# Expert outputs by halves, each waiting for its own buffer, in a graph and mixture-of-experts kernel

**Trace summary.** How to read it: one execution, slowest core, us unless ns; L and a number is a source line. 1 busy time by engine, 2 the same in 40 slices (tenths; PEclk the granted TensorE clock), 3 DMA queues, 4 the chain that set the end, 5 groups by cost and what they waited for, 6 DMA issues and landing times. The chain is left out here.

```text
span 1116.8 us, 31598 instructions
## 1 busy us (share of the span) xinstructions
PE 1033.0 (93%) x8904; PEld 921.4 (83%) x8904; DVE 775.5 (69%) x1951; ACT 729.2 (65%) x2358; POOL 641.9 (57%) x696
## 2 busy tenths in 40 slices
PE   4779999999999999999979999989999999999992
PEld 3557778778788778778768999989999999999992
DVE  5857777887887887887858754446756766666552
ACT  4777997998998989989966555533444544444420
POOL 4777777777777777777710455422445444444542
PEclk9969999999999999999988999989999999999997
DMA  6644444454454544555446333232424443432222
GB/s 203 221 149 140 139 137 145 146 160 143 153 155 141 155 151 144 155 152 152 139 145 232 95 95 95 61 124 71 111 48 119 91 114 77 119 74 56 44 43 24
DMA packets 86657, 137.22 MB, mean 123 GB/s; under 512 B 14894, under 2 KB 65390, under 8 KB 86448
## 3 DMA queue, kind: packets, MB, share of 16 engines
q0 software_dynamic: 31840, 67.39, 24.7%
q1 hardware_dynamic: 50816, 65.44, 17.5%
q10 hardware_dynamic: 3920, 3.41, 0.9%
HBM read 99.48 MB, written 30.95 MB: 117 GB/s over the span
## 5 line engine op out<-in xcount | busy, mean ns | idle before, releaser
L745 POOL DMA_INDIRECT x_wlo<-h_tab,src_sb x392 | 381.4, 973 | 120.4 <-issue 105.5
L776 ACT ACTIVATE hots<-hot,sh_all 128x64 f32<-128x64 f32 x1568 | 383.9, 336 | 1.4 <-DVE hot L895 1.4
L1102 PE MATMUL psY<-prod,hots 128*64 128x128 f32 x2352 | 281.5, 277 | 0.0
L1102 PEld LDWEIGHTS psY<-prod,hots 128*64 128x64 f32 x2352 | 258.0, 138 | 0.0
L1895 ACT ACTIVATE q_hf<-q_psA,x_b 128x256 f32<-128x256 f32 x232 | 110.2, 475 | 193.9 <-PE q_psA L1382 187.6
L1098 PE MATMUL psY<-prod,hots 128*64 128x256 f32 x784 | 222.1, 404 | 0.0
L1839 POOL DMA_INDIRECT out_rows<-q_ob,q_index x56 | 90.2, 1611 | 151.7 <-DMA out_rows<-q_ob,q_index 84.1
L1937 DVE CAST q_hhi<-q_hf 128x256 fp32r<-128x256 f32 x232 | 70.2, 303 | 115.2 <-ACT q_hf L1895 114.3
L1382 PE MATMUL q_psA<-q_xhi,x_whi 128*128 x464 | 132.0, 284 | 4.9 <-issue 4.9
L2029 PE MATMUL q_psB<-x_whi,q_hhi 128*128 128x256 f32 x464 | 134.7, 290 | 0.6 <-DVE q_ob L1958 0.3
L908 DVE TENSOR_TENSOR prod<-psW,x_wlo 128x768 f32<-128x768 f32 x98 | 93.8, 957 | 54.5 <-PE psW L1086 30.7
(11 more groups left out here) (249 smaller groups left out, 2215.4 us busy)
## 6 DMA issues: line engine op xcount, KB each, us to landing
x_raw<-in_w SPq DMA_DIRECT2D x18, 1024.0 KB, 5.7
x_wlo<-h_tab,src_sb POOLq DMA_INDIRECT x392
u_y<-y_sb SPq DMA_DIRECT2D x11, 512.0 KB
x_sb<-in_x SPq DMA_DIRECT2D x5, 640.0 KB, 5.9
h_tab<-x_raw ACTq DMA_DIRECT2D x5, 640.0 KB, 3.4
base_d<-s_sb SPq DMA_DIRECT2D x5, 640.0 KB, 3.7
cols_hi<-xT_d SPq DMA_DIRECT2D x5, 640.0 KB, 4.5
cols_lo<-xT_d SPq DMA_DIRECT2D x5, 640.0 KB, 5.4
```

The lines of the kernel that those rows point to most:

```text
L745: pool.indirect_dma_start(out=rows[t % RING][:, c, :, :].rearrange("p a u -> p (a u)"), out_offset=None, in_=h_tab, in_offset=bass.Indirec ...
L776: ins = nc.scalar.activation(hots[p][:, c, n, :], hot[p][:, c, :], ACT.Copy, scale=sh_all[:, at(j), c, n:n + 1].rearrange("p o n -> p (o n)"))
L1102: ins = nc.tensor.matmul(side[:, k::3 - k, :][:, 0:2, :], hots[p][:, c, k + 1, :], prod[p][:, c, 4::k + 1, :][:, 0:2, :], start=(c == 0 an ...
```

**Old kernel.**

- median of three executions: 1117.51 us (1117.12 to 1120.59)
- profiled execution, its own time: 1118.48 us
- its span in the trace: 1116.8 us
- mean granted TensorE clock: 0.97 of full speed
- TensorE matmul busy: 1033.0 us, 93% of the span
- VectorE busy: 775.5 us, 69%
- ScalarE busy: 729.2 us, 65%
- GpSimd busy: 641.9 us, 57%

**Reference program.**

```python
x = x + gnn(layernorm(x), ...)             # 3125 rows of 256, 50000 edges
h = layernorm(x)
shared = gelu(h @ W1s + b1s) @ W2s + b2s   # 256 -> 1024 -> 256
rw = softmax(h @ Wr)
topw, topi = top_k(rw, 2)
topw = topw / sum(topw)
mask = sum(one_hot(topi, 8) * topw)
for e in range(8):
    priv_e = gelu(h @ W1p[e] + b1p[e]) @ W2p[e] + b2p[e]
out = x + shared + sum_e(priv_e * mask[:, e])
```

**Change tried.**

`output` becomes `half_output`: each half waits for its own buffer (`ob_free` of this half) and is filled, biased and weighed by itself. The first half stands after up block 0 and the second after up block 3, where both stood after block 4. In the last expert's third tile and later ones (`apart`), the output of the tile before stands ahead of the first split and after block 4, where it stood after block 7. The down product of the very last tile is computed half by half, each half in another PSUM bank and with its own signal (`end_down`), and `last_output` follows it half by half.

```diff
--- before.py
+++ after.py
@@ -1795,6 +1795,7 @@
         w1_hi, w1_lo, w2_hi, w2_lo = sem("q_w1_hi"), sem("q_w1_lo"), sem("q_w2_hi"), sem("q_w2_lo")
         up_done, gelu_done, hhi_done, hlo_done = sem("q_up_done"), sem("q_gelu_done"), sem("q_hhi_done"), sem("q_hlo_done")
         down_done, biased_done, ob_done = sem("q_down_done"), sem("q_biased_done"), sem("q_ob_done")
+        end_down = sem("q_end_down")
         block = ctx.enter_context(nc.Block())
         HALF_W = PIECES // 2
 
@@ -1941,35 +1942,53 @@
                 nc.vector.tensor_tensor(hlo[:, f, :], hf[f][:], hhi[:, f, :].bitcast(F32), ALU.subtract
                                         ).then_inc(hlo_done, 1)
 
-            def output(s, e, last=False):
-
-                side = dve.snap(s % 2)
-                rows_out = end_biased if last else biased
+            def biased_half(s, e, m, side, index_out, rows_out):
                 done = within(s - 2)
-                if not last:
-                    dve.wait_ge(ob_free, s * SUB + SUB)
-                dve.wait_ge(down_done, s + 1)
+                nc.vector.tensor_copy(index_out[m][:], meta_all[:, at(done), m, 0:1].rearrange("p o c -> p (o c)"))
+                nc.vector.tensor_tensor(rows_out[:, m, :], psB[:, at(side), m, :].rearrange("p o f -> p (o f)"),
+                                        b2_sb[:, e + 1, :], ALU.add).then_inc(biased_done, 1)
+
+            def weighed_half(s, m, rows_out, ob_out):
+                done = within(s - 2)
+                dve.wait_ge(biased_done, s * SUB + m + 1)
+                nc.vector.tensor_scalar(ob_out[m][:], rows_out[:, m, :],
+                                        meta_all[:, at(done), m, 1:2].rearrange("p o c -> p (o c)").bitcast(F32),
+                                        None, ALU.mult).then_inc(ob_done, 1)
+
+            def half_output(s, e, m):
+
+                dve.wait_ge(ob_free, s * SUB + m + 1)
+                if m == 0:
+                    dve.wait_ge(down_done, s + 1)
+                biased_half(s, e, m, dve.snap(s % 2), index, biased)
+                weighed_half(s, m, biased, ob)
+
+            def last_output(s, e):
+
+                sides = [dve.snap((s + m) % 2) for m in range(SUB)]
                 for m in range(SUB):
-                    nc.vector.tensor_copy((end_index if last else index)[m][:], meta_all[:, at(done), m, 0:1].rearrange("p o c -> p (o c)"))
-                    nc.vector.tensor_tensor(rows_out[:, m, :], psB[:, at(side), m, :].rearrange("p o f -> p (o f)"),
-                                            b2_sb[:, e + 1, :], ALU.add).then_inc(biased_done, 1)
-                for m in range(SUB):
-                    dve.wait_ge(biased_done, s * SUB + m + 1)
-                    nc.vector.tensor_scalar((end_ob if last else ob)[m][:], rows_out[:, m, :],
-                                            meta_all[:, at(done), m, 1:2].rearrange("p o c -> p (o c)").bitcast(F32),
-                                            None, ALU.mult).then_inc(ob_done, 1)
-
-            def tile(s, e, done=None, after=None, late=None, turn=4):
-
+                    dve.wait_ge(end_down, m + 1)
+                    biased_half(s, e, m, sides[m], end_index, end_biased)
+                    weighed_half(s, m, end_biased, end_ob)
+
+            def tile(s, e, done=None, after=None, late=None, apart=None):
+
+                if apart is not None:
+                    half_output(*apart, 0)
                 high(s, 0)
                 for f in range(FC):
                     if f + 1 < FC:
                         high(s, f + 1)
                     low(s, f)
-                    if f == turn and done is not None:
-                        output(*done)
+                    if f == 0 and done is not None:
+                        half_output(*done, 0)
+                    if f == 3 and done is not None:
+                        half_output(*done, 1)
+                    if f == 4 and apart is not None:
+                        half_output(*apart, 1)
                     if f == FC - 1 and late is not None:
-                        output(*late)
+                        half_output(*late, 0)
+                        half_output(*late, 1)
                     if f == 2:
                         split_x(s + 1)
                     if after is not None and f < HALF_W:
@@ -1993,12 +2012,11 @@
                 tile(first, e, (first, e - 1) if e > 0 else None, split_w2 if e > 0 else None)
                 last = e == EXPERTS - 1
                 tile(within(first + 1), e, (within(first + 1), e - 1) if e > 0 else None,
-                     None if last else split_w1, late=(within(first + 2), e) if last else None,
-                     turn=0 if last else 4)
+                     None if last else split_w1, late=(within(first + 2), e) if last else None)
                 dve.sem_inc(begun, 1)
                 further(dve, n, first, lambda s, e=e, last=last:
-                        tile(s, e, None if last else (s, e), late=(within(s + 1, TILES), e) if last else None))
-            output(first + n + 1, EXPERTS - 1, True)
+                        tile(s, e, None if last else (s, e), apart=(within(s + 1, TILES), e) if last else None))
+            last_output(first + n + 1, EXPERTS - 1)
 
         @block.tensor
         def _(pe):
@@ -2032,6 +2050,20 @@
                                                skip_group_check=True)
                 if f == FC - 1:
                     ins.then_inc(down_done, 1)
+
+            def last_down(s, e):
+
+                h, sides = e % 2, [pe.snap((s + m) % 2) for m in range(SUB)]
+                for m in range(SUB):
+                    pe.wait_ge(ob_done, (s + m) * SUB + SUB)
+                    for f in range(FC):
+                        if m == 0:
+                            pe.wait_ge(hlo_done, s * FC + f + 1 + FC)
+                        for k, (a, w) in enumerate(((hhi, whi[1 - h]), (hhi, wlo[1 - h]), (hlo, whi[1 - h]))):
+                            ins = nc.tensor.matmul(psB[:, at(sides[m]), m, :].rearrange("p o f -> p (o f)"),
+                                                   a[:, f, P * m:P * m + P], w2_part(w, f),
+                                                   start=(f == 0 and k == 0), stop=(f == FC - 1 and k == 2))
+                    ins.then_inc(end_down, 1)
 
             def tile(s, e, done=None, fresh=False, apart=False):
 
@@ -2063,10 +2095,7 @@
                 tile(first, e, (within(first - 1), e - 1) if e > 0 else None)
                 tile(within(first + 1), e, (first, e), e > 0)
                 further(pe, n, first, lambda s, e=e: tile(s, e, (within(s - 1), e), apart=e == EXPERTS - 1))
-            last = within(first + n - 1)
-            side = pe.snap(last % 2)
-            for f in range(FC):
-                down(last, EXPERTS - 1, f, side)
+            last_down(within(first + n - 1), EXPERTS - 1)
 
 
 # ---- launch: one core; numpy only lays the inputs out ----
```

**Outcome.** The edit saved 1.5% of the run time.

The changed kernel takes 1102.30 us (median of four, 1100.38 to 1102.96) against 1119.05 us of the kernel before in the same comparison: a ratio of 0.9852 with a 95% interval of 0.9829 to 0.9875, some 16.5 us or 1.5% faster. The forecast was 1108.5 us, with a range of 1105 to 1113: the direction was right, the gain was nearly twice as large. The profiled executions have spans of 1116.8 us before and 1101.2 us after. One of the 13 executions of the kernel before beside the last two experiments ran at a granted clock of 0.611 and took 1576.14 us; only the other twelve, with a median of 1119.8 us, are compared.

A forecast was written before the change was run, and what follows sets the result against it. TensorE was taken as the bound up to about 1050 us, then the chain of indirect adds. Savings of 3.8 + 3.7 + 2 = 9.5 us, less 0.5 us for VectorE holding TensorE, gave 1108.5 us, range 1105 to 1113.

The forecast's parts named there:

- short waits: TensorE up to about 1050 us: works without a pause except waits for gathered rows, 7.0 us in seven places, longest 2.5 us.
- the term of 2 us for TensorE's pace: Tiles before the end: earlier adds free the gathers; half of 4.5 us of waits for rows counted, 2 us saved.
- The term of 3.7 us for the earlier first add of the end: End chain: the add of 1063.24 can start at 1059.5, after transposes at 1055.2 and GpSimd's 4.1 us; 3.7 us saved.
- The term of 3.8 us for shorter steps between tiles: Adds at the end: three steps between tiles shrink by 1.48 us each, one gather gives back 0.6 us; 3.8 us saved.
- the last product by halves brings nothing: Very last down product: half of it lies behind the adds ahead of it and brings nothing by itself.
- The way to no gain: Tile starts: VectorE, waiting for a free half, stalls TensorE 0.3 us in each of 28 tiles, giving back 8.4 us: 1117 us.

The follow-up runs named there:

- the last two experiments: The kernel before with a third PSUM buffer for the down products, 1119.64 us; the kernel before with outputs whole after block 3 instead of block 4, 1126.52 us.

**Why the prediction was right in direction and too small.**

The main cause of the step from 1119.05 to 1102.30 us: in the kernel before, the routed tiles did not run at TensorE's pace but in a circle. VectorE filled both halves of a tile's output after up block 4. That was so late that TensorE often waited for the PSUM buffer which this output reads. The two adds came late with it, and so did GpSimd's gather behind the second add; where a load of weights slowed that gather too, in seven of 25 tiles, TensorE's transposes waited for it. Each wait put off the up blocks, behind whose results VectorE's next output stands. The change fills the first half after block 0, as it needs only the first buffer, and the second after block 3, when the second add has landed. TensorE then ran through 25 tiles, from the second to the 27th group of transposes, without a listed wait, in 296.16 us instead of 305.20 us. That is 9.04 of the 15.6 us between the two profiles, and of the 13.5 us of them that lie behind the entry into the tiles.

An earlier place and finer waits gained nothing one by one: with the halves and their own waits kept but both filled after block 4 the kernel took 1124.10 us, and with the outputs whole but a block earlier 1126.52 us, both slower than the kernel before beside them (1118.89 and 1119.8 us). In the first of these VectorE's output was 0.52 us longer and the gaps of TensorE at the tiles' starts grew from 2.32 to 15.5 us; in the second VectorE waited 22.7 us for adds. Not run were the halves at their new places with the wait for both adds, and either of the two places alone, so how the gain divides among them is not shown.

Point by point:

- That TensorE bounds the tiles up to about 1050 us, but for "short waits" for gathered rows of 7.0 us in all, was read too low. The period between transposes was 12.21 us a tile. The prediction put the work of a tile at some 12.1 us, but its own terms, 96 matmuls at 0.71 us per 6 and 0.44 us of transposes, come to 11.8 us, which is what the changed kernel shows (11.85 us). Rightly added and held against the measured period, they would have shown some 0.4 us lost in each tile.
- The step that failed is the term of 2 us for TensorE's pace, half of 4.5 us of listed waits. It measured 9.04 us. The listed waits miss what the modelled end of the matmul ahead covers: with those parts the gaps ahead of the transposes were 5.77 us, and the waits for the PSUM buffer at the starts of the tiles, some 2.8 us with their slower restarts, were nearly absent from the list (0.3 us). And half of the listed waits was to be given back for VectorE's added waits, but none came back: VectorE shows no wait for a single add's landing in these tiles.
- The term of 3.7 us for the earlier first add of the end was right in size and mechanism: it starts 3.59 us nearer to the transposes ahead of it, because the output is there when the gather has been issued. That it is so close is partly luck: the forecast had the transposes at 1055.2 us, where the kernel before has them at 1054.78 us, and the add 4.3 us behind them, where it came after 4.87 us.
- The term of 3.8 us for shorter steps between tiles failed too, and was too large: the adds of the end took 46.58 instead of 47.48 us, 0.90 us less. One step fell from 5.87 to 4.68 us, 1.19 us where 1.48 us were forecast. The next holds the gather and went from 6.05 to 5.85 us only, and in the third an add landed after 5.28 us where the others took 3.6 to 4.1, so that it went from 5.94 to 6.25 us. With the last product whole this last step was 4.74 us and that kernel's median was still the same, so it is no fixed cost; why that one add was late stays open. The reason given for the long steps, VectorE waiting for both adds, was right at the end: 14.4 us in four waits in the kernel before.
- In the profiles the terms of 3.7, 3.8 and 2 us measured 3.59, 0.90 and 9.04 us. The sum came out too small because the miss of 7 us on TensorE's pace outweighs the miss of 2.9 us on the steps; 3.2 us more of the 16.75 us between the medians are not placed by the profiles.
- That the last product by halves brings nothing was right: with it whole the kernel took 1102.61 us beside 1102.30 us. The last expert's outputs ahead of the splits bring nothing either: with them back after the last block it took 1102.87 us.
- The way to no gain, VectorE waiting for a free half and holding up TensorE, did not come with the change; it showed in another kernel, with the outputs whole after block 3, where VectorE waited 22.7 us for adds and TensorE 13.0 us for VectorE.

Taking away one of TensorE's two waits alone gained nothing here. With a third PSUM buffer in the kernel before, the waits at the tiles' starts fell from 2.32 to 0.09 us and the waits for gathered rows grew from 5.77 to 10.35 us; the kernel took the same time (ratio 1.0007). With the gather moved ahead of the second add, no wait for rows was listed in the tiles, but TensorE waited 34.1 us for the PSUM buffer, and the kernel was 34.9 us slower in all.

The Trainium skill says on its page Perfetto Trace Analysis, in its section Tensor Engine Instruction, that the profiler computes the end of a TensorE instruction from its size and a memory delay and does not observe it. This case fits that: matmuls recorded with 0.28 us start 0.118 us apart, and a wait of 0.17 us behind one shows no idle time. The same page of the Trainium skill advises in Matmul Optimizations to make use of all 8 PSUM banks. The run with a third buffer for the down products, which brought the routed part's PSUM buffers from seven to eight, went that way and gained nothing (1119.64 beside 1119.8 us), as the gathers held TensorE next.

**What to carry to other kernels.**

Where engines wait for each other in a circle, compare the period of a tile with what its work needs on the busiest engine; that difference, and not the list of waits, is what breaking the circle can give (here 12.21 against 11.85 us, 9.04 us over 25 tiles, where the list had 4.5 us for gathered rows). A list of waits behind pipelined matmuls is too short by what the modelled ends cover. Finer waits and an earlier place may each lose alone and win together, as here, so test the pair before dropping either, and look at what the freed engine waits for next. Look also at which other transfers a late gather meets: here it made TensorE wait only beside a load of weights.

**What the runs showed of the hardware that was not expected.**

Splitting VectorE's output into two halves, each with its own product behind its own sum, made it 1.90 us long instead of 1.38 us. The weighing of a half waits for the sum of the same half, some 0.15 us each time (4.3 us in 26 listed waits in the changed kernel). In the whole output the other half's sum stands between the two, and no wait is listed there.

A matmul that restarts behind a wait is followed by the next one after 0.21 to 0.22 us instead of 0.118 us (807.52 to 807.74 in the kernel before, 808.47 to 808.68 with the halves after block 4), so that such a wait costs TensorE about 0.1 us beyond itself. The first matmul behind a group of transposes, where nothing waited, shows the same (747.85 to 748.06 in the changed kernel), so the wait itself need not be the reason.

In the kernel before, the seven second gathers that were issued with a 1 MB load of weights in flight landed 4.2 to 6.2 us after their issue, those of the other tiles 2.6 to 4.0 us.
